# The closing arithmetic of a chunk of attention rows, moved from VectorE to GpSimd

## The chip, the cores and the metric

The kernel runs on one core of a Trainium2 chip. The metric is the device time of one execution in microseconds (us). Three runs of the kernel before took 2519.46, 2520.98 and 2521.91 us; the median is 2520.98 us. A separate execution was recorded by the profiler.

TensorE (PE in the rows, PEld for its weight loads), VectorE (DVE), ScalarE (ACT), GpSimd (POOL) and SyncE (SP, which issues the transfers) run their own instruction streams and meet only at semaphores. The names in brackets are used from here on. A semaphore is a counter; `wait_ge(s, n)` holds an engine's stream until the counter is at least n, and `.then_inc(s, 1)` raises it when the instruction has completed.

## The reference, cut to what matters

Four layers over x of shape 4096 x 128, each added to x: a filtered graph layer, a mixture of experts, graph attention with 8 heads, a second mixture of experts. The change lies in the attention:

```python
attn_logits = logit_parent[:, None, :] + logit_child[None, :, :]
attn_logits = jax.nn.leaky_relu(attn_logits, 0.2)
attn_logits = jnp.where(jnp.abs(adj_matrix)[..., None] != 0.0, attn_logits, 0.0)
attn_probs = jax.nn.softmax(attn_logits, axis=1)
out = jnp.einsum('ijh,jhc->ihc', attn_probs, node_feats)
```

For each row i and head h this is a quotient: a sum of weights times features over the nodes j, by the sum of the weights. A present edge has one of two exponentials as its weight (by the sign of the logit), an absent edge has exp(0), scaled by the row's maximum.

## The kernel before, in words

The attention's main block (the scope `rows`) works through the rows in 8 chunks of W = 512. A chunk has two halves, g = 0 and g = 1, of four heads each; a half has 32 steps, j = 0 to 31, one for each tile of 128 nodes.

In a step VectorE builds the 0/1 selection for two of the four heads (`below`, L1272: a `tensor_scalar` from SBUF to SBUF), ScalarE for the two others (L1234), VectorE masks all four with the edges (`pick`, L1284: a `tensor_tensor` on int32, both inputs in SBUF), and TensorE multiplies the four masks with the node values into `sel_ps` (L1179, four matmuls). Beside that TensorE has edge sums to do: in half 0 four matmuls a tile (L1149 three times, L1151), in half 1 three (L1160). They run LEAD = 4 tiles ahead of the step, five tiles at the start of a half, so that the last four steps of a half have none.

The masks lie in a ring of RING = 4 slots. VectorE's stream in iteration j is: `below(j + 1)`, which waits until TensorE has finished step j - 3; `pick(j)`; then whatever else is placed at this j. VectorE can so be up to three steps ahead of TensorE. ScalarE is held by the same ring. Between halves VectorE runs `take_sums` (L1293, four instructions), for which TensorE must have finished step 31; TensorE's next half does its edge sums meanwhile and then needs the four sums and the first `pick`.

Small matmuls go into one accumulator bank, `misc_ps`, by turns: the gathered sums of half 0 of a chunk (event FIRST, at j = 5 of half 1), those of half 1 (event TAIL, at j = 5 of the next chunk's half 0), and the bound of the rows (event BOUND, at j = 13 of half 0).

The closing arithmetic of chunk c - 1 (`finish`, L1302) is run by VectorE in half 0 of chunk c, one part at each of the iterations j = 10 to 17, 19 and 20 (`FINISH_AT`, L1335). Part 0 adds the numerators from the bank to `zsum` (`take_num`, L1299). Part 1 multiplies the two halves of `total` by the first scale (L1311, twice) and `absent` by the second (L1313); part 2 multiplies `hole_sum` (L1317); part 3 adds both (L1321, 128x1024); parts 4 to 7 take the reciprocals of the denominators in quarters (L1326, 128x128); part 8 multiplies (L1329); part 9 adds to x (L1333). Then SyncE stores x (L1084). The scales are prepared by VectorE at j = 18 (L1357, L1359, from the bank) and by ScalarE at j = 22 (L1251, L1253). The closing is done eight times: seven times in the loop `Fori(1, CHUNKS)`, and once after it (`after`, L1362), with nothing beside it. GpSimd has no instruction in this block. Elsewhere it works beside VectorE: in the mixtures of experts it splits the normed x (L733, L736), and in the staging of the weights it computes their low parts (L546).

Of the kernel before, what the change touches and what calls it, by code (L numbers as in the profile page):

```python
# [791 lines left out]
def attention(nc, x_dram, xn_dram, edges_dram, absent_dram, feats_dram, u_dram, w_t, bias, a_parent, a_child,  # L792
# [18 lines left out]
    with Scope(nc, "attn") as s:  # L811
# [210 lines left out]
        def event(c, e):  # L1022

            return c * EVENTS + e

        with Scope(nc, "rows") as t:
# [34 lines left out]
            with nc.Block() as block:  # L1061
# [138 lines left out]
                def _(act):  # L1200
# [24 lines left out]
                    def run(c, tail):  # L1225
                        for g in range(2):
                            n = c * 2 + g
                            act.wait_ge(u_in[g], c * 16 + 16)
                            for j in range(TILES):
# [17 lines left out]
                                if j in (12, 16, 20, 24):  # L1247
                                    make_rho(n, g, (j - 12) // 4)
                                if g == 0 and j == 22:
                                    act.wait_ge(misc_taken, event(c, BOUND) * 2 + 2)  # L1250
                                    nc.scalar.activation(scales_i[:, 0, :], scales_i[:, 0, :], ACT.Exp,  # L1251
                                                         scale=0.2).then_inc(scales_ready, 1)
                                    nc.scalar.activation(scales_i[:, 1, :], scales_i[:, 1, :], ACT.Exp,  # L1253
                                                         scale=-1.0).then_inc(scales_ready, 1)
# [6 lines left out]
                    act.wait_ge(big_ready, 1)  # L1261
                    each_chunk(act, run, after)

                @block.vector
                def _(dve):
# [30 lines left out]
                    def take_num(c, e, g):  # L1296
                        rows = slice(g * 64, g * 64 + 64)
                        dve.wait_ge(misc_mm, event(c, e) + 1)
                        nc.vector.tensor_tensor(total[rows, 0, :], misc_ps[rows, :], zsum[rows, :],  # L1299
                                                ALU.add).then_inc(misc_taken, 1)  # L1300

                    def finish(c, part):  # L1302
                        done = (c - 1) * FINAL
                        if part == 0:
                            take_num(c, TAIL, 1)
                        elif part == 1:
                            dve.wait_ge(misc_taken, event(c, TAIL) * 2 + 2)
                            dve.wait_ge(scales_ready, c * 2)
                            dve.wait_ge(x_in, c * 32)
                            for nd in range(2):  # L1310
                                nc.vector.tensor_tensor(total[:, nd, :], total[:, nd, :], scales_i[:, 0, :],  # L1311
                                                        ALU.mult).then_inc(final, 1)
                            nc.vector.tensor_tensor(both[:, 1, :], absent[:, :], scales_i[:, 1, :],  # L1313
                                                    ALU.mult).then_inc(final, 1)
                        elif part == 2:
                            dve.wait_ge(hole_taken, c + 1)
                            nc.vector.tensor_tensor(both[:, 0, :], hole_sum[:, :], scales_i[:, 1, :],  # L1317
                                                    ALU.mult).then_inc(final, 1)
                        elif part == 3:
                            dve.wait_ge(final, done + 4)  # L1320
                            nc.vector.tensor_tensor(total[:, :, :], total[:, :, :], both[:, :, :],  # L1321
                                                    ALU.add).then_inc(final, 1)
                        elif part in (4, 5, 6, 7):
                            quarter = slice((part - 4) * (W // 4), (part - 3) * (W // 4))
                            dve.wait_ge(final, done + 5)
                            nc.vector.reciprocal(total[:, 1, quarter], total[:, 1, quarter]).then_inc(final, 1)  # L1326
                        elif part == 8:
                            dve.wait_ge(final, done + 9)
                            nc.vector.tensor_tensor(total[:, 0, :], total[:, 0, :], total[:, 1, :],  # L1329
                                                    ALU.mult).then_inc(final, 1)  # L1330
                        else:
                            dve.wait_ge(final, done + 10)
                            nc.vector.tensor_tensor(x[:, :], x[:, :], total[:, 0, :], ALU.add).then_inc(x_ready, 1)  # L1333

                    FINISH_AT = (10, 11, 12, 13, 14, 15, 16, 17, 19, 20)  # L1335

                    def run(c, tail):
                        for g in range(2):
# [3 lines left out]
                            for j in range(TILES):  # L1342
# [7 lines left out]
                                pick(c, g, j)  # L1350
                                if g == 0 and tail and j in FINISH_AT:
                                    finish(c, FINISH_AT.index(j))
                                if g == 1 and j == 10:
                                    take_num(c, FIRST, 0)
                                if g == 0 and j == 18:
                                    dve.wait_ge(misc_mm, event(c, BOUND) + 1)
# [5 lines left out]
                    def after(c):  # L1362
                        take_sums(c, 0, c * 2 - 1)
                        for part in range(10):
                            finish(c, part)

# [106 lines left out]
```

## Time and profile before

| | |
|---|---|
| median of three runs | 2520.98 us |
| the profiled execution | 2522.42 us, of which its span 2520.6 us |
| attention's rows block within the span | about 1010 to 2019 us |
| busy over the span | PE 2279.0, DVE 1896.4, ACT 1537.8, POOL 77.3 us |
| mean granted TensorE clock | 0.936 of full |

Times in rows are from the start of the span. A busy PE is not a PE at its peak, since the ends of matmuls are modelled; the starts show its pace. Idle time of an engine that others don't wait for costs nothing.

### The profile page before, as it was taken

What the parts mean: (1) busy time and instruction counts of PE and PEld (TensorE: products, weight loads), DVE (VectorE), ACT (ScalarE), POOL (GpSimd) and SP (SyncE); (2) the same over time, 40 slices, a digit from 0 to 9 for tenths busy, and PEclk for the clock granted to TensorE, in tenths of its full rate; (3) what the DMA queues carried; (4) which work ended last, traced back from release to release, by engine and by line L of the source; (5) the groups of instructions that cost most, each with busy time, mean ns of one, the idle gap of its engine ahead of it and who ended that gap; (6) DMA issues with size and microseconds to landing.
All of it is one profiled execution on the core that took longest, in us unless ns stands there. A gap on an engine that the chain in (4) does not pass through costs nothing. (4 is left out here: it accounts for less than half of the span.)

```text
span 2520.6 us, 32310 instructions
## 1 busy us (share of the span) xinstructions
PE 2279.0 (90%) x8832; PEld 1301.0 (52%) x8832; DVE 1896.4 (75%) x3118; ACT 1537.8 (61%) x2392; POOL 77.3 (3%) x43
## 2 busy tenths in 40 slices
PE   7999975899999851899999999999999875999999
PEld 2444423788888530344434444444444334777777
DVE  2788854677777536688888888888888726888888
ACT  2444431788888527686868686777777522555554
POOL 0000003000000000000000000000000012000000
PEclk8999985999999965899999999999999967999999
DMA  2788840321111021111111120202020123113110
GB/s 103 254 306 305 305 172 1 69 67 33 33 35 31 34 103 18 69 43 43 43 42 54 30 62 22 70 19 70 22 62 25 33 109 69 34 33 65 35 33 33
DMA packets 59508, 188.62 MB, mean 75 GB/s; under 512 B 5737, under 2 KB 6761, under 8 KB 49545
## 3 DMA queue, kind: packets, MB, share of 16 engines
q1 hardware_dynamic: 59426, 187.74, 25.0%
q14 instruction: 57, 0.47, 0.1%
q8 instruction: 25, 0.41, 0.1%
HBM read 160.05 MB, written 27.67 MB: 74 GB/s over the span
## 5 line engine op out<-in xcount | busy, mean ns | idle before, releaser
L1234 ACT ACTIVATE rows_picked<-rows_u,rows_big_gap 128x512 fp8e4<-128x512 f32 x1024 | 672.7, 712 | 264.9 <-PE rows_sel_ps L1179 239.6
L1272 DVE TENSOR_SCALAR rows_picked<-rows_u,attn_gap 128x512 fp8e4<-128x512 f32 x1024 | 445.2, 477 | 140.1 <-PE rows_sel_ps L1179 112.3
L1179 PE MATMUL rows_sel_ps<-rows_picked,attn_vz 128*102 128x512 fp8e4 x2048 | 528.1, 384 | 9.6 <-DVE rows_picked L1284 8.3
L750 DVE TENSOR_TENSOR ffn_hid_low<-ffn_hid,ffn_hid_high 128x512 fp32r<-128x512 f32 (+1 forms) x480 | 333.3, 707 | 114.7 <-ACT ffn_hid_high L706 108.9
L1284 DVE TENSOR_TENSOR rows_picked<-rows_picked,rows_edges 128x512 int32<-128x512 int32 x512 | 348.0, 682 | 7.0 <-ACT rows_picked L1234 7.0
L1179 PEld LDWEIGHTS rows_sel_ps<-rows_picked,attn_vz 128*102 128x102 bf16 x2048 | 238.5, 125 | 219.7 <-issue 72.7
L706 ACT CAST ffn_hid_high<-ffn_hid 128x512 fp32r<-128x512 f32 (+1 forms) x480 | 289.4, 621 | 16.3 <-DVE ffn_hid L782 16.3
L1149 PE MATMUL rows_z_ps<-rows_edges,attn_z_feats 128*128 128x512 fp8e4 x768 | 209.7, 382 | 60.1 <-DMA rows_scale_v<-scales 60.1
L717 ACT ACTIVATE ffn_hid<-ffn_up_ps,experts_bup 128x512 f32<-128x512 f32 x288 | 199.3, 696 | 69.0 <-PE ffn_up_ps L691 68.2
L296 PE MATMUL graph_feat_ps<-graph_sim,graph_g 128*128 128x512 f32 x512 | 232.9, 598 | 5.0 <-ACT graph_sim L327 5.0
L327 ACT ACTIVATE graph_sim<-graph_sim 128x2048 f32<-128x2048 f32 x64 | 122.3, 1911 | 159.0 <-DVE graph_sim L365 159.0
L720 ACT ACTIVATE ffn_hid<-ffn_up_ps 128x512 f32<-128x512 f32 (+1 forms) x192 | 114.6, 597 | 162.5 <-PE ffn_up_ps L691 162.5
L1160 PE MATMUL rows_f_ps<-rows_edges,attn_feats 128*128 128x512 fp8e4 x768 | 202.4, 379 | 0.0
L365 DVE SCALAR_TENSOR_TENSOR graph_sim<-graph_adj 128x2048 f32<-128x2048 f32 x64 | 146.5, 2290 | 49.4 <-PE graph_feat_ps L296 49.4
L782 DVE TENSOR_TENSOR ffn_hid<-ffn_hid,ffn_up_ps 128x512 f32<-128x512 f32 (+1 forms) x192 | 131.3, 685 | 58.5 <-ACT ffn_hid L720 52.3
L691 PE MATMUL ffn_up_ps<-ffn_xn_high,back_up_high 128*128 128x512 f32 (+1 forms) x384 | 152.1, 396 | 8.5 <-POOL ffn_xn_low L736 8.5
L296 PEld LDWEIGHTS graph_feat_ps<-graph_sim,graph_g 128*128 128x128 f32 x512 | 98.2, 192 | 107.7 <-issue 98.7
L691 PE MATMUL ffn_up_ps<-ffn_xn_low,back_up_high 128*128 128x512 f32 (+1 forms) x384 | 151.9, 396 | 0.0
L691 PE MATMUL ffn_up_ps<-ffn_xn_high,back_up_low 128*128 128x512 f32 (+1 forms) x384 | 151.5, 395 | 0.0
L1149 PEld LDWEIGHTS rows_z_ps<-rows_edges,attn_z_feats 128*128 128x128 bf16 x768 | 72.1, 98 | 151.9 <-issue 79.4
L691 PE MATMUL ffn_up_ps<-ffn_xn_high,experts_up_high 128*128 128x512 f32 x288 | 114.8, 398 | 8.5 <-POOL ffn_xn_low L736 8.5
L1160 PEld LDWEIGHTS rows_f_ps<-rows_edges,attn_feats 128*128 128x128 bf16 x768 | 74.6, 98 | 88.1 <-issue 6.1
(177 smaller groups left out, 2970.1 us busy)
## 6 DMA issues: line engine op xcount, KB each, us to landing
graph_adj<-adj SPq DMA_DIRECT2D x64, 1024.0 KB, 6.6
ffn_gates<-gates SPq DMA_DIRECT2D x16, 2048.0 KB, 14.5
rows_edges<-edges SPq DMA_DIRECT2D x35, 512.0 KB, 3.9
rows_u<-u SPq DMA_DIRECT2D x17, 1024.0 KB, 8.6
edges<-graph_edges SPq DMA_DIRECT2D x64, 256.0 KB, 3.5
staged_up<-up SPq DMA_DIRECT2D x1, 2728.0 KB, 13.3
staged_up<-up SPq DMA_DIRECT2D x1, 2304.0 KB, 9.1
staged_down<-down SPq DMA_DIRECT2D x1, 2304.0 KB, 12.8
```

Of the source, the lines that this page charges most:

```text
L296: last = nc.tensor.matmul(feat_ps[:, cc, :], g[:, j, :], sim[:, k % 2, u, :], start=j == 0, stop=j == TILES - 1)
L365: nc.vector.scalar_tensor_tensor(out=sim[:, k % 2, :, :], in0=adj[:, k % RING, :, :], scalar=0.0, in1=adj[:, k % RING, :, :], op0=ALU.max, ...
L691: last = nc.tensor.matmul(up_ps[i][0:widths[b], b, :], up[w][:, i, e, starts[b]:starts[b] + widths[b]], xn_part[m][:, cc, :], start=k == 0 ...
L706: nc.scalar.copy(hid_part[0][0:widths[b], q % 2, b, :], hid[0:widths[b], q % 2, b, :]).then_inc(high_ready, 1)
L717: nc.scalar.activation(to, src, ACT.Gelu, bias=bup[0:widths[b], e, b:b + 1]).then_inc(act_ready, 1)
L750: nc.vector.tensor_tensor(hid_part[1][at], hid[at], hid_part[0][at], ALU.subtract).then_inc(low_ready, 1)
L1149: nc.tensor.matmul(z_ps[:, :], z_feats[:, tile, part, :], edges[:, tile, :], start=first and part == 0, stop=final_ and part == 2)
L1160: last = nc.tensor.matmul(f_ps[:, :], feats[:, tile, part, :], edges[:, tile, :], start=first and part == 0, stop=final_ and part == 2)
L1179: last = nc.tensor.matmul(sel_ps[0:BOTH, i, :], vz[:, j, GROUP * g + i, :], picked[:, j % RING, i, :], start=first, stop=final_)
L1234: last = nc.scalar.activation(picked[:, j % RING, i, :], u[:, g, i, :], ACT.Relu, bias=big_gap[:, j, h:h + 1], scale=-BIG, saturate=False)
L1272: last = nc.vector.tensor_scalar(picked[:, j % RING, i, :], u[:, g, i, :], gap[:, j, h:h + 1], None, ALU.is_lt, saturate=False)
L1284: nc.vector.tensor_tensor(mask, mask, edges[:, j:j + 1, :].bitcast(I32).broadcast_to([P, GROUP, W // 4]), ALU.bitwise_and).then_inc(picked ...
```

## The change

The seven `tensor_tensor` of the closing go to GpSimd, which gets a stream of its own for them. VectorE keeps `take_num` and the four reciprocals. The two multiplications that need no numerators (`absent` and `hole_sum`) come first in GpSimd's stream. The reciprocals move from j = 14 to 17 to j = 24 to 27, the scales on VectorE from j = 18 to j = 20, with a wait for GpSimd's four multiplications, and those on ScalarE from j = 22 to j = 24. `take_num` of event FIRST now waits for `x_ready` itself.

```diff
-                                if g == 0 and j == 22:
+                                if g == 0 and j == 24:
                                     act.wait_ge(misc_taken, event(c, BOUND) * 2 + 2)
...
+                @block.gpsimd
+                def _(pool):
+                    def finish(c):
+                        done = (c - 1) * FINAL
+                        pool.wait_ge(scales_ready, c * 2)
+                        pool.wait_ge(x_in, c * 32)
+                        nc.gpsimd.tensor_tensor(both[:, 1, :], absent[:, :], scales_i[:, 1, :], ALU.mult).then_inc(final, 1)
+                        pool.wait_ge(hole_taken, c + 1)
+                        nc.gpsimd.tensor_tensor(both[:, 0, :], hole_sum[:, :], scales_i[:, 1, :], ALU.mult).then_inc(final, 1)
+                        pool.wait_ge(misc_taken, event(c, TAIL) * 2 + 2)
+                        for nd in (1, 0):
+                            nc.gpsimd.tensor_tensor(total[:, nd, :], total[:, nd, :], scales_i[:, 0, :],
+                                                    ALU.mult).then_inc(final, 1)
+                        pool.wait_ge(final, done + 4)
+                        nc.gpsimd.tensor_tensor(total[:, :, :], total[:, :, :], both[:, :, :], ALU.add).then_inc(final, 1)
+                        pool.wait_ge(final, done + 9)
+                        nc.gpsimd.tensor_tensor(total[:, 0, :], total[:, 0, :], total[:, 1, :], ALU.mult).then_inc(final, 1)
+                        pool.wait_ge(final, done + 10)
+                        nc.gpsimd.tensor_tensor(x[:, :], x[:, :], total[:, 0, :], ALU.add).then_inc(x_ready, 1)
+
+                    with pool.Fori(1, CHUNKS + 1) as c:
+                        finish(c)
...
                         dve.wait_ge(misc_mm, event(c, e) + 1)
+                        if e == FIRST:
+                            dve.wait_ge(x_ready, c + 1)
...
-                    def finish(c, part):
...
-                    FINISH_AT = (10, 11, 12, 13, 14, 15, 16, 17, 19, 20)
+                    def invert(c, quarter):
+                        at = slice(quarter * (W // 4), (quarter + 1) * (W // 4))
+                        dve.wait_ge(final, (c - 1) * FINAL + 5)
+                        nc.vector.reciprocal(total[:, 1, at], total[:, 1, at]).then_inc(final, 1)
...
-                                if g == 0 and tail and j in FINISH_AT:
-                                    finish(c, FINISH_AT.index(j))
+                                if g == 0 and tail and j == 10:
+                                    take_num(c, TAIL, 1)
+                                if g == 0 and tail and 24 <= j < 28:
+                                    invert(c, j - 24)
...
-                                if g == 0 and j == 18:
+                                if g == 0 and j == 20:
+                                    if tail:
+                                        dve.wait_ge(final, (c - 1) * FINAL + 4)
...
                         take_sums(c, 0, c * 2 - 1)
-                        for part in range(10):
-                            finish(c, part)
+                        take_num(c, TAIL, 1)
+                        for quarter in range(4):
+                            invert(c, quarter)
```

## Rows read from the trace of the kernel before

**Rows 1.** Windows: PE, PEld, DVE, ACT, POOL busy us (instructions), TensorE clock, DMA share, GB/s.

```profile
1200.00:1800.00 600.00, 592.62 (x2445) 267.38 (x2445) 520.65 (x1045) 447.38 (x696) 0.00 (x0) 1.00 0.16 44
```

**Rows 2.** Waits in 1200 to 1800 us: who for whom, total us, times, longest.

```profile
DVE rows_picked L1272 <- PE rows_sel_ps L1179: 64.0, 48, 5.1
PE rows_sel_ps L1179 <- DVE rows_picked L1284: 6.7, 10, 1.1
```

**Rows 3.** Timeline (start us, us, engine, line) of chunk 1, half 0, steps 7 to 12.

```profile
1160.32 1.07 PE L1179 MATMUL rows_sel_ps<-rows_picked,attn_vz 128*102 128x512 fp8e4 x4
...
1161.55 0.88 DVE L1272 TENSOR_SCALAR rows_picked<-rows_u,attn_gap 128x512 fp8e4<-128x512 f32 x2 [0.48 <-PE rows_sel_ps L1179]
...
1162.35 0.68 DVE L1284 TENSOR_TENSOR rows_picked<-rows_picked,rows_edges 128x512 int32<-128x512 int32 x1
...
1163.79 0.88 DVE L1272 TENSOR_SCALAR rows_picked<-rows_u,attn_gap 128x512 fp8e4<-128x512 f32 x2
...
1166.20 1.07 PE L1179 MATMUL rows_sel_ps<-rows_picked,attn_vz 128*102 128x512 fp8e4 x4
...
1170.12 1.07 PE L1179 MATMUL rows_sel_ps<-rows_picked,attn_vz 128*102 128x512 fp8e4 x4
```

**Rows 4.** Timeline of VectorE catching up: two iterations after the closing's last part.

```profile
1188.39 0.87 DVE L1272 TENSOR_SCALAR rows_picked<-rows_u,attn_gap 128x512 fp8e4<-128x512 f32 x2
...
1189.79 0.87 DVE L1272 TENSOR_SCALAR rows_picked<-rows_u,attn_gap 128x512 fp8e4<-128x512 f32 x2
```

**Rows 5.** VectorE's groups by line, 1000 to 2020 us: busy us, mean ns.

```profile
L1311 DVE TENSOR_TENSOR rows_total<-rows_total,rows_scales_i 128x512 f32<-128x512 f32 x16 | 10.3, 683 | 0.0
L1321 DVE TENSOR_TENSOR rows_total<-rows_total,rows_both 128x1024 f32<-128x1024 f32 x8 | 9.7, 1216 | 0.0
```

**Rows 6.** Timeline: a reciprocal and what follows it; TensorE's step 20.

```profile
1175.08 0.94 DVE L1326 RECIPROCAL rows_total<-rows_total 128x128 f32<-128x128 f32 x1
...
1175.94 0.78 DVE L1272 TENSOR_SCALAR rows_picked<-rows_u,attn_gap 128x512 fp8e4<-128x512 f32 x2
...
1186.67 1.07 PE L1179 MATMUL rows_sel_ps<-rows_picked,attn_vz 128*102 128x512 fp8e4 x4
```

**Rows 7.** Timeline of the end of half 0 and the start of half 1.

```profile
1200.39 4.76 PE L1179 MATMUL rows_sel_ps<-rows_picked,attn_vz 128*102 128x512 fp8e4 x20
...
1202.42 1.29 DVE L1284 TENSOR_TENSOR rows_picked<-rows_picked,rows_edges 128x512 int32<-128x512 int32 x2
1203.63 1.67 DVE L1272 TENSOR_SCALAR rows_picked<-rows_u,attn_gap 128x512 fp8e4<-128x512 f32 x4
...
1205.29 2.48 DVE L1293 TENSOR_TENSOR rows_sums<-rows_sel_ps,rows_rho 102x512 f32<-102x512 f32 x4
...
1208.76 1.20 PE L1179 MATMUL rows_sel_ps<-rows_picked,attn_vz 128*102 128x512 fp8e4 x4 [0.38 <-DVE rows_picked L1284]
```

**Rows 8.** GpSimd's two-input instruction of 128x512, VectorE idle: ns min/median/max, in 2100 to 2120 us.

```profile
L736 POOL TENSOR_TENSOR ffn_xn_low<-back_xn,ffn_xn_high x2: 1261/1270/1278, 2112.1 to 2114.1; 128x512 fp32r<-128x512 f32 x2
```

**Rows 9.** Timelines: VectorE pairs without and with GpSimd; a VectorE cast beside GpSimd.

```profile
592.39 1.30 DVE L750 TENSOR_TENSOR ffn_hid_low<-ffn_hid,ffn_hid_high 128x512 fp32r<-128x512 f32 x2 [0.40 <-ACT ffn_hid_high L706]
...
2212.70 1.87 POOL L736 TENSOR_TENSOR ffn_xn_low<-back_xn,ffn_xn_high 128x512 fp32r<-128x512 f32 x1 [0.18 <-POOL ffn_xn_high L733]
2212.74 2.38 DVE L750 TENSOR_TENSOR ffn_hid_low<-ffn_hid,ffn_hid_high 128x512 fp32r<-128x512 f32 x2
...
415.27 9.89 POOL L546 TENSOR_TENSOR experts_down_low<-staged_down,experts_down_high 128x4608 fp32r<-128x4608 f32 x1
...
418.02 7.28 DVE L565 CAST route_rank<-route_rank_i 128x256 f32<-128x256 int32 x1
```

**Rows 10.** Timeline of the last closing, after the loop.

```profile
2007.51 0.69 DVE L1299 TENSOR_TENSOR rows_total<-rows_misc_ps,rows_zsum 64x512 f32<-64x512 f32 x1 [6.54 <-PE rows_misc_ps L1136]
...
2012.03 3.39 DVE L1326 RECIPROCAL rows_total<-rows_total 128x128 f32<-128x128 f32 x4
...
2016.89 0.35 SPq L1084 DMA_DIRECT2D x<-rows_x  x1
```

More of the change, by code:

```diff
@@ L1298, in take_num @@
                         dve.wait_ge(misc_mm, event(c, e) + 1)
+                        if e == FIRST:
+                            dve.wait_ge(x_ready, c + 1)
                         nc.vector.tensor_tensor(total[rows, 0, :], misc_ps[rows, :], zsum[rows, :],
                                                 ALU.add).then_inc(misc_taken, 1)
-                    def finish(c, part):
[L1303 to L1333, printed above, removed]
```

## The prediction

> **What bounds the kernel now.** I read four views in this order: busy time by stretch, the waits, the timeline of one half, and the timeline of the last closing. In the middle of the attention's rows block TensorE is busy for 592.6 of 600 us at the full granted clock, VectorE for 520.7, ScalarE for 447.4, GpSimd not at all [rows 1]. A busy TensorE need not be at its peak, so the waits come next: VectorE stood still for TensorE for 64.0 us there, TensorE for VectorE only 6.7 us, in 10 waits [rows 2]; the one shown in rows 7 lies at the start of a half. The timeline says the same of a single step. TensorE starts the four matmuls of step 7 at 1160.32 us and those of step 12 at 1170.12: 1.96 us a step, the same while VectorE waits for it and while VectorE runs the closing arithmetic [rows 3]. VectorE's own iteration costs 1.40 us when nothing holds it [rows 4], so it regains 0.56 us a step and is then stopped by the ring of four. At full lead the pick of step 10 ends at 1163.03 and TensorE wants it at 1166.20; with 0.38 us from a pick's end to the matmul [rows 7], VectorE may be 2.8 us late in mid half before TensorE notices [rows 3]. So the closing runs in time that VectorE has to spare, and TensorE sets the pace.
>
> There is one place where VectorE has nothing to spare. The last four steps have no edge sums, so TensorE runs through steps 27 to 31 in 4.76 us (20 matmuls from 1200.39), while VectorE, held by the ring until step 27's matmuls are done, gives the last two picks at 1202.42 to 1203.71, goes on with four selections until 1205.30, and starts the sums at 1205.29. The next half's first step waits for them and for the first pick [rows 7]. Whatever delays VectorE between about 1198 and 1205 us delays the boundary by as much.
>
> **What is removed.** Per closing VectorE loses six 128x512 instructions of 0.683 us and one 128x1024 of 1.216 us: 5.31 us, in the loop 7 x 5.31 = 37.2 us [rows 5]. All of it lies under TensorE's pace, so I put its gain at 0. The cover is certain as long as the late steps don't have it. From the other side: could all of TensorE's waits for VectorE go, that would be 6.7 us over the five chunks that 600 us nearly hold, 1.4 us a chunk, but the one shown lies at a boundary, where nothing of the closing stands in either version.
>
> **What is added on GpSimd.** Its undisturbed two-input instruction of 128x512 takes 1.26 us [rows 8]; 9.89 us for 4608 columns gives about 2.15 ns a column and so 2.36 us for 128x1024, an estimate [rows 9]. Per closing: 6 x 1.26 + 2.36 = 9.9 us. By itself this is hidden. The price lies in what it does to VectorE. Two VectorE instructions, each with two SBUF inputs, take 1.30 us alone and 2.38 us when a GpSimd instruction of the same kind runs beside them: VectorE lost 1.08 us, and the GpSimd instruction took 1.87 instead of 1.26, so each stood still for the other. A cast of 128x256 with one SBUF input, started at 418.02 inside a 9.89 us GpSimd instruction, ended at 425.30, 0.14 us after the latter's end at 425.16: it was stopped for all of it [rows 9]. The pick has two SBUF inputs. The selection has one and goes from SBUF to SBUF, as the cast did; a pair of them needs 0.79 us, 0.39 us for 512 columns, which is faster than the picks' 0.61. I take both as stoppable. No row shows GpSimd against these two, so the loss per 128x512 instruction is bounded by 0 and 1.26 us; I take 1.08, the nearest row, and 2.36 - 0.18 = 2.2 for the 128x1024 one (bounds 0 and 2.36).
>
> The Trainium skill has a rule on this ("SBUF — State Buffer", section "Who interferes with whom"): VectorE in a two-port mode, or with two SBUF inputs, and GpSimd exclude each other for a whole instruction, and whoever comes second is fully blocked. The cast's row agrees. Taken to the letter the loss would be the whole 1.26 and 2.36 us, which gives the dear variant below instead of the forecast.
>
> Now the stretches of one chunk.
>
> (a) *The two early multiplications.* They wait for x_in, whose landing no row here fixes, but which is asked for at the chunk's start. By step 6 VectorE is at full lead, and behind step 5 TensorE's gathered sums give it a pause of 5.1 us, the longest wait [rows 2]: 2.2 us lost, below its 2.8 us. 0; were a third instruction's time lost too, at most 0.5.
>
> (b) *Two multiplications and the addition, behind take_num.* VectorE resumes at 1163.79 [rows 3]. To the end of the pick of step 12 it needs 2 x 1.40 + 0.07 = 2.87 us, and 1.08 + 1.08 + 2.2 = 4.36 us are lost if all three get in before that pick: 1171.02. TensorE wants step 12 at 1170.12, and the pick must end up to 0.38 earlier: late by 0.9 to 1.3 us. I take 1.1. It recovers afterwards at 0.56 us a step.
>
> (c) *The scales at j = 20.* The same two instructions as at j = 18; the new wait finds its four multiplications done some 15 us before. Behind it on VectorE stands iteration 21. 0. ScalarE's two exponentials at j = 24 fall to an engine that is busy for 447 of 600 us [rows 1]. 0. The reordered store and the load of u behind it in SyncE's queue move by some 2 us, and the load is wanted only after the whole of half 1. 0.
>
> (d) *Reciprocals at j = 24 to 27.* A reciprocal takes 0.86 us of VectorE's time [rows 6]. In iteration 24 VectorE starts when step 21 is done, 1186.67 + 1.96 + 1.23 = 1189.86 (1.23 us from the matmuls' start to VectorE's, rows 3 and 6). Four iterations of 1.40 + 0.86 end at 1198.90, three of 1.40 at 1203.10, the last pick 0.68 later: 1203.78, against 1203.71 before. The later place uses up all the lead, at no cost by itself: 0.1 us.
>
> (e) *GpSimd's multiplication and addition behind the last reciprocal.* Both get ready after 1198.9, between picks 28 and 31, where VectorE has nothing to spare: 2 x 1.08 = 2.16 us, all of it on the boundary. With (d) 2.2 us.
>
> Sum of a chunk: 1.1 + 2.2 = 3.3 us, seven times 23.1 us.
>
> **The last closing** has nothing beside it. From take_num's end at 2008.20 to x it took 8.7 us [rows 10]. Now: 0.15 for the semaphore, 1.26 + 1.2 for the multiplications (those of `both` are done before), 0.2 + 2.36 for the addition, 0.1 + 3.39 for the reciprocals, 0.1 + 1.26 + 0.2 + 1.26: 11.5 us. On the path, +2.8 us (bounds: +2 with gaps of 0.05, +4 with the multiplications at their 1.87 us).
>
> In all +25.9 us on the profiled execution's 2522.4 us. That lies 1.4 us above the median of 2520.98, to which I add the same: 2547 us.
>
> **The rivals.**
>
> *No collision.* The selection and the pick don't meet GpSimd. For it: no row has these two instructions beside it. Against it: both rows that have something like them. Then only the end counts: +2.8, 2524 us. Chance 0.12.
>
> *GpSimd gives way.* It gets in only when VectorE pauses. For it: in the rows the second of the two VectorE instructions may not yet have been waiting when GpSimd got in. Then (b) costs nothing, since at full lead VectorE pauses 0.48 us each step, and of (e) the multiplication falls into the sums, which read one input from the accumulator, and the addition meets the first picks of the next half: 1.08 a chunk, 7.6 + 2.8 = 10.4, 2531 us. Chance 0.15.
>
> *The dear variant.* Full 1.26 and 2.36 us: (b) gives 1163.79 + 2.87 + 4.88 + 0.38 - 1170.12 = 1.8, (e) 2.5, together 4.3 a chunk, 30.1 + 2.8: 2554 us. Chance 0.15.
>
> *Faster.* VectorE has 5.3 us less a chunk and might arrive at the half boundary earlier, so that TensorE's 1.4 us of waits a chunk go: it decides if VectorE can start the sums before 1205.29. That is 7 x 1.4 - 2.8 = 7 us less, 2514 us. Against it: the ring lets the last picks go no earlier than step 27's end, whatever VectorE saved, and the sums need step 31. Chance 0.03.
>
> **How the numbers follow.** The forecast, 2547 us, has 0.55; cheap or late collisions make 0.15, the dear ones 0.15, none 0.12, faster 0.03. Under 0.2% or 5 us, which is about what the measurement can tell, lies the case without collision: same 0.12. Slower 0.85, faster 0.03. The range runs from 2523, just under the end's cost alone, to 2559, above the dear variant; either end leaves out less than one in ten.
>
> **What would show it.** In the changed kernel the picks and selections beside GpSimd should last up to 1.1 us longer than their 0.68 and 0.48; TensorE should wait for picks near step 12 and near steps 28 to 31 of half 0 of chunks 1 to 7, the latter about 2 us; the distance from chunk to chunk should grow by 3.3 us; the last closing should take 11.5 us. Unlengthened picks beside GpSimd and an unchanged distance would refute it; so would a wait whose cause is ScalarE or a transfer.

## The result: 20.5 us slower, at two places of each chunk

The changed kernel takes 2540.72 us (median; 2540.45 to 2542.39), the kernel before 2520.23 us in the same comparison. The ratio is 1.0082, with a 95% interval of 1.0064 to 1.0099. Forecast were 2547 us.

The windows of the profile after, with the columns of [rows 1], for the same stretch in the middle of the rows block, and then, as in [rows 2], who waited for whom there.

```profile
1200.00:1800.00 600.00, 581.12 (x2392) 260.99 (x2391) 525.91 (x991) 438.65 (x681) 52.34 (x34) 1.00 0.16 44
```

```profile
DVE rows_picked L1295 <- PE rows_sel_ps L1179: 58.4, 39, 4.9
PE rows_sel_ps L1179 <- DVE rows_picked L1307: 18.5, 30, 1.5
```

TensorE is busy for 11.5 us less of 600 at the same granted clock, and it waits for VectorE's picks 30 times instead of 10, for 18.5 us instead of 6.7 us. VectorE is busy for 525.9 us where it had been for 520.7, although it has lost 5.3 us of work a chunk: being stopped counts as being busy. A chunk takes 125.9 us instead of 123.2 (mean of the six distances between the starts of the sums at the end of half 0). (The selection is L1295 here, the pick L1307.)

The first place, in chunk 1 behind the taking of numerators (timeline of the kernel after; start, duration, engine, line). It answers to [rows 3].

```profile
1160.91 0.69 DVE L1324 TENSOR_TENSOR rows_total<-rows_misc_ps,rows_zsum 64x512 f32<-64x512 f32 x1
...
1161.63 1.89 DVE L1295 TENSOR_SCALAR rows_picked<-rows_u,attn_gap 128x512 fp8e4<-128x512 f32 x2
1161.68 2.97 POOL L1275 TENSOR_TENSOR rows_total<-rows_total,rows_scales_i 128x512 f32<-128x512 f32 x2 [10.70 <-DVE rows_total L1324]
...
1163.45 1.75 DVE L1307 TENSOR_TENSOR rows_picked<-rows_picked,rows_edges 128x512 int32<-128x512 int32 x1
...
1164.73 2.67 POOL L1278 TENSOR_TENSOR rows_total<-rows_total,rows_both 128x1024 f32<-128x1024 f32 x1
...
1165.12 2.96 DVE L1295 TENSOR_SCALAR rows_picked<-rows_u,attn_gap 128x512 fp8e4<-128x512 f32 x2
...
1168.00 0.68 DVE L1307 TENSOR_TENSOR rows_picked<-rows_picked,rows_edges 128x512 int32<-128x512 int32 x1
...
1168.83 1.04 PE L1179 MATMUL rows_sel_ps<-rows_picked,attn_vz 128*102 128x512 fp8e4 x4 [0.79 <-DVE rows_picked L1307]
```

These lines show three VectorE groups that are too long: a pair of selections of 1.89 us (0.88 alone), a pick of 1.75 (0.68 alone), a pair of 2.96 beside the 128x1024 addition. Together they lose 4.2 us. GpSimd needs no pause of VectorE to get in: its addition begins inside the pick and takes 2.67 us instead of 2.34 alone, while VectorE goes from the pick to the next selection without a gap. TensorE, whose step before started at 1166.01, would have started step 12 at 1167.97 and starts it at 1168.83: 0.86 us late.

The second place, the end of the same half. It answers to [rows 7].

```profile
1197.28 1.79 DVE L1295 TENSOR_SCALAR rows_picked<-rows_u,attn_gap 128x512 fp8e4<-128x512 f32 x2
1197.44 1.35 POOL L1280 TENSOR_TENSOR rows_total<-rows_total 128x512 f32<-128x512 f32 x1 [30.03 <-DVE rows_total L1330]
...
1198.87 1.32 POOL L1282 TENSOR_TENSOR rows_x<-rows_x,rows_total 128x512 f32<-128x512 f32 x1
1198.99 1.75 DVE L1307 TENSOR_TENSOR rows_picked<-rows_picked,rows_edges 128x512 int32<-128x512 int32 x1
1199.07 1.07 PE L1179 MATMUL rows_sel_ps<-rows_picked,attn_vz 128*102 128x512 fp8e4 x4
...
1200.89 1.04 PE L1179 MATMUL rows_sel_ps<-rows_picked,attn_vz 128*102 128x512 fp8e4 x4 [0.76 <-DVE rows_picked L1307]
...
1202.28 1.04 PE L1179 MATMUL rows_sel_ps<-rows_picked,attn_vz 128*102 128x512 fp8e4 x4 [0.35 <-DVE rows_picked L1307]
...
1203.67 1.90 PE L1179 MATMUL rows_sel_ps<-rows_picked,attn_vz 128*102 128x512 fp8e4 x8 [0.36 <-DVE rows_picked L1307]
...
1205.72 2.49 DVE L1316 TENSOR_TENSOR rows_sums<-rows_sel_ps,rows_rho 102x512 f32<-102x512 f32 x4
```

From step 27's matmuls to the sums it is 1205.72 - 1199.07 = 6.65 us; before it was 1205.29 - 1200.39 = 4.90 [rows 7]. So the boundary is 1.75 us late. The waits are the same within 0.02 us in all seven chunks, but for chunk 5, whose first place has a wait of 1.46 us instead of 0.80. There the two multiplications run back to back, and the addition meets the pick of step 11, one step sooner, before VectorE has regained the 0.56 us of that step:

```profile
1664.84 3.01 DVE L1295 TENSOR_SCALAR rows_picked<-rows_u,attn_gap 128x512 fp8e4<-128x512 f32 x2
1664.89 2.68 POOL L1275 TENSOR_TENSOR rows_total<-rows_total,rows_scales_i 128x512 f32<-128x512 f32 x2 [13.62 <-DVE rows_total L1324]
...
1667.64 2.40 POOL L1278 TENSOR_TENSOR rows_total<-rows_total,rows_both 128x1024 f32<-128x1024 f32 x1
1667.77 2.83 DVE L1307 TENSOR_TENSOR rows_picked<-rows_picked,rows_edges 128x512 int32<-128x512 int32 x1
```

**The balance over the profiled execution** (2538.8 us span against 2520.6, 18.2 us more; the medians lie 20.5 apart, because the profiled execution of the kernel before is 2.2 us above its median). I split it at GpSimd's reduction in the stage before the rows block (930.5 us before, 928.5 after) and at the issue of the last store of x3.

| | before | after | difference |
|---|---|---|---|
| to the reduction | 930.5 | 928.5 | -2.0 |
| reduction to last store | 1086.4 | 1109.0 | +22.6 |
| last store to the end | 503.7 | 501.3 | -2.4 |

The first line varies from 928.5 to 932.9 over the thirteen kernels profiled here, whatever they change, so I count it as chance. The 22.6 us are 18.5 in the loop up to the last of the seven late boundaries, 1.7 in the last half, and 2.4 in the last closing. From the two places one would expect 7 x (0.86 + 1.75) + 0.7 (chunk 5) = 19.0 for the loop; the missing 0.5 us stays open. The last closing, which answers to [rows 10]:

```profile
2010.76 1.77 POOL L1270 TENSOR_TENSOR rows_both<-rows_absent,rows_scales_i 128x512 f32<-128x512 f32 x1 [55.03 <-DMA rows_absent<-absent]
...
2013.95 1.04 PE L1179 MATMUL rows_sel_ps<-rows_picked,attn_vz 128*102 128x512 fp8e4 x4 [0.96 <-DVE rows_picked L1307]
2015.62 1.04 PE L1179 MATMUL rows_sel_ps<-rows_picked,attn_vz 128*102 128x512 fp8e4 x4 [0.63 <-DVE rows_picked L1307]
...
2025.72 0.69 DVE L1324 TENSOR_TENSOR rows_total<-rows_misc_ps,rows_zsum 64x512 f32<-64x512 f32 x1 [6.54 <-PE rows_misc_ps L1136]
...
2037.52 0.35 SPq L1084 DMA_DIRECT2D x<-rows_x  x1
```

From the taking of numerators to the store 11.80 us against 9.38: +2.4. The 1.7 us ahead of it were not forecast: the two early multiplications, which are hidden near step 6 in the loop, fall here on the last steps of the last half, where VectorE has nothing to spare (0.96 + 0.63 us of waits).

One thing between the sums and the closing differs without any edit. TensorE gathers the last sums with eight matmuls (L1133) after an idle time of 2.6 us. They take 5.40 us both before and after, but between 3.70 and 7.09 us in other runs: 7.09 in a kernel below (library) that has the same instructions there as the kernel before. In the kernel before the granted clock is 0.50 of full there (1.2 instead of 2.4 GHz, windows from 2002 to 2005 us); in the run with 3.70 it stays at 1.00.

```profile
2003.00:2004.00 1.00, 1.00 (x3) 0.36 (x2) 0.00 (x0) 0.00 (x0) 0.00 (x0) 0.50 0.00 0
```

So a stretch that ends at the last store can differ by up to 3.4 us by this alone, and the distance from chunk to chunk is the cleaner measure of what happens in the loop.

### The profile page after: what moved, and what is told of

Same layout as the page of the kernel before. It is cut to its first block and busy times, and to the rows that moved or that the text cites. A ratio compares the mean times of both kernels' runs of the same rounds, so it can differ in the third digit from the quotient of the medians.

```text
span 2538.8 us, 32362 instructions
## 1 busy us (share of the span) xinstructions
PE 2279.5 (90%) x8832; PEld 1299.2 (51%) x8832; DVE 1914.1 (75%) x3062; ACT 1539.5 (61%) x2392; POOL 165.1 (7%) x99
## 5 line engine op out<-in xcount | busy, mean ns | idle before, releaser
L1295 DVE TENSOR_SCALAR rows_picked<-rows_u,attn_gap 128x512 fp8e4<-128x512 f32 x1024 | 485.1, 516 | 134.9 <-PE rows_sel_ps L1179 107.1
L1307 DVE TENSOR_TENSOR rows_picked<-rows_picked,rows_edges 128x512 int32<-128x512 int32 x512 | 367.1, 719 | 7.1 <-ACT rows_picked L1234 7.1
## 6 DMA issues: line engine op xcount, KB each, us to landing
staged_up<-up SPq DMA_DIRECT2D x1, 2728.0 KB, 13.3
```

Of the source, the lines that this page charges most:

```text
L1295: last = nc.vector.tensor_scalar(picked[:, j % RING, i, :], u[:, g, i, :], gap[:, j, h:h + 1], None, ALU.is_lt, saturate=False)
L1307: nc.vector.tensor_tensor(mask, mask, edges[:, j:j + 1, :].bitcast(I32).broadcast_to([P, GROUP, W // 4]), ALU.bitwise_and).then_inc(picked ...
```

## The experiments

My theory: a GpSimd instruction stops VectorE's selections and picks while it runs, and this costs time only where VectorE's lead of the ring is used up. Rivals: the new places of the reciprocals and scales cost by themselves; GpSimd's work costs by its amount, wherever it stands. In the texts on record "before" is at about 2521 us. The mean distances from chunk to chunk in all thirteen traces:

| kernel | us a chunk |
|---|---|
| before; hoist; library; rank_first; kinds | 123.24; 123.24; 123.33; 123.29; 123.23 |
| after | 125.92 |
| tiny | 123.28 |
| one_late; one_mid | 124.22; 123.21 |
| early | 124.27 |
| paced; paced_lastdve | 124.42; 124.37 |
| spread | 123.30 |

**tiny: the same instructions, 8 columns wide.** It leaves out the other columns of the closing arithmetic.

```diff
-    nc.gpsimd.tensor_tensor(both[:, 1, :], absent[:, :], scales_i[:, 1, :], ALU.mult)
+    nc.gpsimd.tensor_tensor(both[:, 1, 0:8], absent[:, 0:8], scales_i[:, 1, 0:8], ALU.mult)
     (the six others alike)
```

> The changed kernel with all seven GpSimd instructions cut from 512 (or 1024) to 8 columns a row; the other columns of the closing arithmetic are left out. Order, waits, reciprocals at steps 24 to 27 and scales at step 20 stay. Collision (GpSimd stops VectorE for as long as it runs): the waits of TensorE near step 12 and near steps 28 to 31 go, so the distance between chunks falls from 125.9 to about 123.1 us; the last closing gets shorter by some 6 us; in all about 2540.7 - 20 - 6 = 2515 us. Placement (the late reciprocals and the new waits cost, not the collision): the distance stays at about 125.9 us and only the 6 us go: 2535 us.

Measured 2515.47 us (ratio to before 0.998, 0.997 to 0.9989). TensorE's waits for VectorE from 1262 to 2000 us are 8.2 us in 12 waits, as in the kernel before (8.0 in 12), against 22.1 in 36 after:

```profile
PE rows_sel_ps L1179 <- DVE rows_picked L1307: 8.2, 12, 1.1
```

With all waits and places kept and only the length of GpSimd's instructions gone, the loop's cost is gone: 123.28 us a chunk. The placement rival falls.

**one_late and one_mid: one instruction, two places.** The kernel before with one GpSimd addition of 128x512 a chunk on data of its own.

```diff
+    nc.gpsimd.memset(spare[:, :, :], 0.0).then_inc(spare_used, 1)
+    pool.wait_ge(spare_used, 1)
+    with pool.Fori(1, CHUNKS) as c:
+        pool.wait_ge(spare_used, c)
+        pool.wait_ge(step_mm, c * 2 * TILES + (27 + 1 + RING))    # one_mid: 21
+        nc.gpsimd.tensor_tensor(spare[:, 0, :], spare[:, 0, :], spare[:, 1, :], ALU.add).then_inc(spare_used, 1)
```

> The kernel before with one added GpSimd addition of 128x512 a chunk, on data that nothing else uses, released when TensorE has finished step 27 of half 0; seven of them. Collision: each delays VectorE's last selection or pick by 1.1 us and with it the half boundary, 7 x 1.1 = 7.7 us, and by moving GpSimd's code switch out of the routing stage behind the attention some 3 us are won: 2525 us, and the picks beside it last up to 1.1 us longer. GpSimd gives way: no pick is longer, 2517 us.

> The same single GpSimd addition a chunk in the kernel before, but released after step 21. Collision, hidden by the ring's lead: a selection or pick beside it is 1.1 us longer as in the late one, and nothing of it shows in the time: 2517 us (the 3 us of the code switch are won here too), so 7.7 us less than the late one. If the collision costs wherever it is: both the same, 2525 us.

Measured 2526.71 us for the late one (1.0021, 1.0012 to 1.0031), 2517.59 for the middle one (0.9988, 0.9978 to 0.9997). From the reduction to the last store it is 1093.2 us in the late one, 1086.2 in the middle one, 1086.4 before: 7.0 us, 1.0 a chunk (the gathering took 5.40 us in all three). The medians lie 9.1 us apart, but the late kernel's ten executions spread from 2523.21 to 2532.23 us, and I don't know why. Late (timeline, chunk 2; the selection is L1283, the pick L1295, the matmul L1181):

```profile
1324.81 1.26 POOL L1273 TENSOR_TENSOR rows_spare<-rows_spare 128x512 f32<-128x512 f32 x1 [123.04 <-PE rows_sel_ps L1181]
1324.89 1.86 DVE L1283 TENSOR_SCALAR rows_picked<-rows_u,attn_gap 128x512 fp8e4<-128x512 f32 x2 [0.48 <-PE rows_sel_ps L1181]
1326.67 1.28 DVE L1295 TENSOR_TENSOR rows_picked<-rows_picked,rows_edges 128x512 int32<-128x512 int32 x2
1327.50 1.90 PE L1181 MATMUL rows_sel_ps<-rows_picked,attn_vz 128*102 128x512 fp8e4 x8 [1.05 <-DVE rows_picked L1295]
```

Middle:

```profile
1311.79 1.62 POOL L1273 TENSOR_TENSOR rows_spare<-rows_spare 128x512 f32<-128x512 f32 x1 [121.71 <-PE rows_sel_ps L1181]
1311.81 1.89 DVE L1283 TENSOR_SCALAR rows_picked<-rows_u,attn_gap 128x512 fp8e4<-128x512 f32 x2
```

The collision is the same, 1.0 us on a pair of selections; one becomes a wait of TensorE of 1.05 us, the other nothing. This pair of runs shows the theory most directly. The middle lines also show that GpSimd does not wait for a pause: VectorE has none there, and GpSimd's instruction takes 1.62 us instead of 1.26, about as much longer as one selection lasts, and then stops the other one. (In the late lines VectorE had just paused for 0.48 us, so they don't decide this.)

**kinds: which GpSimd instructions do it.** One execution of the kernel before with four kinds of GpSimd instruction in half 0.

```diff
+    (after step 0)  nc.gpsimd.memset(spare[:, 0, :], 0.0)
+    (after step 2)  nc.gpsimd.tensor_copy(spare[:, 0, :], spare[:, 1, :])
+    (after step 21) nc.gpsimd.tensor_tensor(spare[:, 0, :], spare[:, 0, :], spare[:, 1, :], ALU.add)
+    (after step 24) nc.gpsimd.tensor_tensor(spare[:, 0, 0:64], spare[:, 0, 0:64], spare[:, 1, 0:64], ALU.add)
```

> The kernel before with four added GpSimd instructions in half 0 of chunks 1 to 7, on data of their own: a memset of 128x512 released by step 0, a copy of 128x512 by step 2, an addition of 128x512 by step 21, an addition of 128x64 by step 24. Read from it: which VectorE instructions beside each are longer. Exclusive interface, as I hold it: selections (one input, SBUF to SBUF, at over one element a cycle) are stopped by all of them; picks (two inputs) by the copy and the additions, perhaps not by the memset, which reads nothing; the small addition stops them for 0.2 us at most. If only GpSimd's two-input instructions did it, memset and copy would leave all at 0.48 and 0.68 us. The time is not the point; about 2520 us.

```profile
1264.38 1.23 DVE L1292 TENSOR_SCALAR rows_picked<-rows_u,attn_gap 128x512 fp8e4<-128x512 f32 x2
1264.65 0.68 POOL L1273 MEMSET rows_spare<- 128x512 f32 x1 [69.69 <-PE rows_sel_ps L1181]
...
1268.58 0.89 POOL L1276 COPY rows_spare<-rows_spare 128x512 f32<-128x512 f32 x1 [3.25 <-PE rows_sel_ps L1181]
1268.92 1.23 DVE L1292 TENSOR_SCALAR rows_picked<-rows_u,attn_gap 128x512 fp8e4<-128x512 f32 x2
...
1317.17 0.98 POOL L1282 TENSOR_TENSOR rows_spare<-rows_spare 128x64 f32<-128x64 f32 x1 [4.27 <-PE rows_sel_ps L1181]
1317.29 0.68 DVE L1304 TENSOR_TENSOR rows_picked<-rows_picked,rows_edges 128x512 int32<-128x512 int32 x1
1317.89 0.93 DVE L1292 TENSOR_SCALAR rows_picked<-rows_u,attn_gap 128x512 fp8e4<-128x512 f32 x2
```

The memset and the copy lengthen the selections beside them from 0.88 to 1.23 us: a GpSimd instruction with one input, or none, stops them too, for less. The addition of 64 columns lasted 0.98 us because it waited for the pick, and cost VectorE 0.06 us. The pick never stood beside the memset, so whether a memset stops it stays open. The copy began inside a pick in six chunks and took 0.88 to 0.89 us; in chunk 1, where VectorE paused, it took 0.61: it waited for the pick. The execution took 2517.34 us.

**early: the late pair moved to where there is lead.**

```diff
-    if g == 0 and tail and 24 <= j < 28: invert(c, j - 24)
+    if g == 0 and tail and 19 <= j < 23: invert(c, j - 19)
     (VectorE's scales at j = 17 instead of 20, ScalarE's at 22 instead of 24)
```

> The changed kernel with the reciprocals at steps 19 to 22 instead of 24 to 27, VectorE's scales at step 17 instead of 20 and ScalarE's at step 22 instead of 24. GpSimd's work is the same, but its last two instructions now fall into steps 22 to 26, where VectorE can be 2.8 us late. Collision at a tight place: of 2.6 us a chunk only the 0.8 us near step 12 stay, 7 x 1.75 = 12 us less than the changed kernel: 2528.5 us. GpSimd's work costs wherever it stands: 2541 us.

Measured 2534.02 us, with an unusual spread (2529.63 to 2536.09 in four runs; ratio 1.0054, 1.0037 to 1.0071). The profiled execution is the 2529.63 one. Its trace agrees with the expectation: in chunk 2 the only listed wait in mid half is that of 0.80 us at 1295.71 (a further 0.2 us is lost at 1318.28), and the distance from chunk to chunk is 1.65 us shorter than in the changed kernel, against 1.75 forecast. Reduction to last store takes 1095.8 us, 13.3 less than in the changed kernel, of which 1.7 are the shorter gathering (3.70 us). The median is 5.5 us above the forecast of 2528.5. Why other executions take up to 6 us more I can't say; none of them has a trace.

**paced and paced_lastdve: GpSimd's work in single doses.** The second also has VectorE do the closing after the loop.

```diff
+    def after_step(c, j):
+        pool.wait_ge(step_mm, c * 2 * TILES + (j + 1 + RING))
     (second multiplication: after_step 10; addition in two halves: 12 and 14; last addition: 21)
```

> The early version (reciprocals at steps 19 to 22, scales at 17 and 22), and GpSimd's instructions in the loop are spread: the second multiplication waits for step 10, the addition is split into two of 128x512 that wait for steps 12 and 14, the last addition waits for step 21. Collision, hidden if it comes in small doses: each costs VectorE 1.1 us, which it regains in two steps, so no wait of TensorE but those at the half boundaries; the distance between chunks is 123.1 us as before. The last closing stays on GpSimd, +2.4 us against before, and the code switch gives -3.0: 2520.5 us. If GpSimd's work costs by its amount, as in the early version: about 2530 us.

> The paced version with the last closing, after the loop, on VectorE, the two multiplications that need no numerators first. The loop as in the paced one; the last closing 2.4 us shorter than on GpSimd and 1.3 more for the two that go ahead: 2520.5 - 3.7 = 2516.8 us. If relieving VectorE of 5.3 us a chunk were worth anything, it would be less than the hoist version run beside it; by my account both are equal.

Measured 2531.61 us (1.0037, 1.0022 to 1.0051) and 2525.26 us (1.0012, 1.0003 to 1.0022). I had missed by 11 and 8 us. The first place was gone, but a wait of 1.1 us stood at step 23 of each chunk:

```profile
1312.27 0.95 DVE L1341 RECIPROCAL rows_total<-rows_total 128x128 f32<-128x128 f32 x1
...
1313.13 1.80 DVE L1306 TENSOR_SCALAR rows_picked<-rows_u,attn_gap 128x512 fp8e4<-128x512 f32 x2
1313.30 1.35 POOL L1289 TENSOR_TENSOR rows_total<-rows_total 128x512 f32<-128x512 f32 x1 [12.94 <-DVE rows_total L1341]
...
1314.86 1.77 DVE L1318 TENSOR_TENSOR rows_picked<-rows_picked,rows_edges 128x512 int32<-128x512 int32 x1
...
1316.77 1.04 PE L1179 MATMUL rows_sel_ps<-rows_picked,attn_vz 128*102 128x512 fp8e4 x4 [1.11 <-DVE rows_picked L1318]
```

I had counted doses of 1.1 us two steps apart and forgotten what VectorE does itself there. Half of the addition (1.0), the scales (1.33) and four reciprocals (0.86 each) are 5.8 us in six steps that give back 3.4, and the two collisions come on top. The pick of step 23 ends at 1316.63; at full lead it would have ended at 1312.4, and it may be 2.8 to 3.0 us late. That is the same account of the lead, done properly. The remaining distance of the first, reduction to last store 1098.9 us, is 12.5 us above the kernel before: 7 x 1.18 = 8.3 in the loop, the rest the closing on GpSimd (2.6) and the collision ahead of it (1.7).

**spread: the account done properly.**

```diff
-    (addition: 12 and 14; reciprocals at j = 19 to 22; last multiplication at once; last addition: 21)
+    (addition: 12 and 13; reciprocals at j = 18 to 21; last multiplication: 20; last addition: 22)
```

> The paced_lastdve version waited 1.1 us a chunk for VectorE at step 23: the last part of the addition, the scales, four reciprocals and GpSimd's last two instructions came within eight steps. Here the addition's halves wait for steps 12 and 13 (the second falls into the pause of step 13), the reciprocals stand at 18 to 21, the last multiplication waits for step 20 and the last addition for step 22. By the ring's account VectorE is never over 2.6 us late and has its full lead back at step 28: no wait in mid half, distance between chunks 123.1 us, 2525.3 - 7 x 1.1 = 2517.6 us, the same as the hoist version (2518.4) although VectorE does 5.3 us a chunk less. If GpSimd's 9.9 us a chunk cost by themselves: 2525 us as before the change of places.

Measured 2518.70 us (0.9987, 0.9978 to 0.9996), 6.6 us less than paced_lastdve. TensorE's waits are back at those of the half boundaries (chunks 2 to 7):

```profile
PE rows_sel_ps L1179 <- DVE rows_picked L1317: 8.3, 12, 1.2
```

A chunk takes 123.30 us, as in the kernel before. Reduction to last store takes 1086.4 us, with the gathering at 7.03 us; in hoist it is 1084.4 with the gathering at 5.40. So all of GpSimd's 9.9 us a chunk can be hidden, and VectorE's relief of 5.3 us a chunk is worth nothing: the time is that of hoist, below, where VectorE does all of it. The rival by amount falls.

**library and hoist: the 2.4 us behind the last store.**

```diff
+    nc.gpsimd.memset(spare[:, :, 0:8], 0.0).then_inc(spare_used, 1)
+    pool.wait_ge(spare_used, 1)
+    nc.gpsimd.tensor_tensor(spare[:, 0, 0:8], spare[:, 0, 0:8], spare[:, 1, 0:8], ALU.add).then_inc(spare_used, 1)
     (hoist: in the last closing both[:, 1] and both[:, 0] are computed ahead of take_num)
```

> The kernel before with one GpSimd memset and one addition of 128x8 at the start of the rows block, on data of their own. Code switch theory: GpSimd changes its code there instead of in the routing stage behind the attention, where in the kernel before its first instruction started 6.9 us after the block's other engines; its low parts end earlier and VectorE's cast, which they block, with them: the stage from the last store of attention to the end takes 500.7 instead of 503.7 us: 2518 us. If the 3 us came from something else in the changed kernel: 2521 us.

> The library version, and in the last closing VectorE does the two multiplications that need no numerators before it takes the numerators, in its wait for TensorE's gathered sums. 1.3 us less than the library version: 2516.7 us.

Measured 2519.29 us (0.9991, 0.9981 to 1.0001: not told from no change) and 2518.44 us (0.9989, 0.9979 to 0.9998). From the last store to the end it is 501.6 and 501.0 us, and 499.5 to 502.0 in all twelve kernels in which GpSimd has an instruction in the rows block, against 503.7 in the one without, of which there is one trace. In the kernel before, the routing stage behind the attention begins like this, while the same stage of the changed kernel has both starts at 2084.92:

```profile
2063.50 4.74 ACT L536 CAST back_up_high<-staged_up 128x5456 fp32r<-128x5456 f32 x1 [16.45 <-PEq L73]
...
2070.36 0.45 POOL L542 IOTA route_rank_i<- 128x256 int32 x1 [1139.48 <-issue]
```

GpSimd is 6.9 us late there, and in the kernel before two configuration instructions (MODIFY_POOL_CONFIG) stand at that line. In library they stand at the added addition instead, which starts only 12.2 us after the memset ahead of it:

```profile
1012.76 0.19 POOL L1270 TENSOR_TENSOR rows_spare<-rows_spare 128x8 f32<-128x8 f32 x1 [12.17 <-issue]
```

I take this for a change of GpSimd's code after the reduction, though the profile doesn't say what is loaded. What is shown is that the delay, and the two instructions with it, move to the first GpSimd instruction behind the reduction that isn't a memset, and in the rows block nobody waits for it. VectorE's cast of the ranks, blocked by GpSimd's low parts, then takes 5.20 us instead of 8.20 in the changed kernel. The net gain of 2.4 us in the profile is no larger than the spread of the other twelve, and library's time doesn't confirm it by itself; that the moved delay makes the 2.4 is likely and not shown. Library missed its forecast by 1.3 us, hoist by 1.7.

**rank_first: who is blocked in routing.** The hoist version, with this cast ahead of the wait for the logits.

```diff
+    dve.wait_ge(ranked, 1)
+    done(nc.vector.tensor_copy(rank[:, :, :], rank_i[:, :, :]))
     dve.wait_ge(logits, 1)
```

> The hoist version (as before, with GpSimd's code switch moved and two multiplications of the last closing ahead), and in both routing stages VectorE makes its cast of the ranks before it waits for the logits, so not beside GpSimd's low parts. If GpSimd blocked only this cast, both stages would be 7 and 5 us shorter: 2505 us. If it blocks every VectorE instruction with two inputs in SBUF too, the product of probabilities three instructions later is stopped until GpSimd is done, and only the reduction and the reciprocal are won, 1 us in each stage: 2514.7 us. I expect the latter.

Measured 2517.55 us (0.9979, 0.9969 to 0.9989), faster than the kernel before and, among the kernels with the full arithmetic and more than one timed execution, the lowest median, though one_mid (2517.59) and hoist can't be told from it. I had expected 2514.7. That is far from the 2505 us of the other reading, in which only the cast is blocked, and the trace says why. The cast takes 0.29 us, and the block passes to the product with two inputs in SBUF, 0.42 us when alone; the reduction and the reciprocal between them run freely beside GpSimd (first routing stage):

```profile
414.31 9.90 POOL L546 TENSOR_TENSOR experts_down_low<-staged_down,experts_down_high 128x4608 fp32r<-128x4608 f32 x1
...
418.20 0.35 DVE L568 RECIPROCAL route_total<-route_total 128x32 f32<-128x32 f32 x1
418.58 5.90 DVE L569 TENSOR_TENSOR route_prob<-route_prob,route_total 128x256 f32<-128x256 f32 x1
```

## Why the prediction was right, and where it was off

- *What bounds.* Right. TensorE sets the pace, and 5.3 us a chunk taken from VectorE gave nothing (spread against hoist).
- *The price of a collision.* I took 1.08 us from the experts' rows; selections and picks lose 0.91 to 1.07 beside 128x512, and 2.1 beside 128x1024 against my 2.2. "No collision" is refuted by one_late, "GpSimd gives way" by one_mid and by the first place of the changed kernel, where GpSimd gets in without a pause of VectorE.
- *(a)* Right in the loop: no wait. Wrong for the closing after the loop, which I called free of collisions: there the same two multiplications meet the last steps of the last half, 1.7 us.
- *(b)* Forecast 1.1 (0.9 to 1.3), measured 0.86 in six chunks and 1.5 in one. The three stops are 4.2 us instead of 4.36, and from the pick's end (1168.68) to the matmul it is 0.15 us here, not up to 0.38.
- *(c), (d)* Right: tiny keeps both and has no wait in mid half. SyncE's store of x moves much further than the 2 us that I named, from 1187.10 to 1200.22 in chunk 1, and costs nothing either.
- *(e)* Forecast 2.2 (with (d)), measured 1.75. The two stops are 0.91 + 1.07 = 1.98 us instead of 2.16. The other 0.2 us is lead that (d) had put at nothing. Without the stops VectorE would reach its last selections before the boundary at 1202.06 - 1.98 = 1200.08, but the ring frees the slot only when step 27 is done, 1199.07 + 1.23 = 1200.30. It would have stood 0.22 us there anyway, and 1.98 - 0.22 = 1.76.
- *Last closing.* Forecast +2.8, measured +2.4: GpSimd's addition took 2.34 us and its pair of multiplications 2.48.
- *Not forecast*: -2.4 us behind the attention, likely from GpSimd's moved delay (above), and -2.0 us ahead of it by chance of one execution.

The sum was 25.9 us; the loop brought 18.5 instead of 23.1, and a chunk grew by 2.7 us, not by 3.3. In the end it was 22.6 in the block less the 2.4 behind it. The mechanism was forecast; that the total came as near as it did owes something to luck, since an unforecast 1.7 and an unforecast -2.4 us nearly cancel, and the loop's shortfall of 4.6 is most of the distance between 25.9 and 20.5.

The rule of the Trainium skill ("SBUF — State Buffer", section "Who interferes with whom") says that a GpSimd instruction that reads SBUF and a VectorE one with two SBUF inputs exclude each other, that a VectorE one in a two-port mode and any of GpSimd do too, and that VectorE's other instructions with one SBUF input don't collide. This case agrees in kind. Stopped are those with two SBUF inputs (the product of 5.90 us, the picks) and two fast one-input kinds (the cast, 0.29 us for 256 columns, and the selections, 0.39 us for 512), while the reciprocal beside GpSimd keeps its 0.35 us. In size the block is almost complete, but it counts only from VectorE's arrival. In one_late the selection arrives 0.08 us after GpSimd's start, with 1.18 us of its 1.26 to come, and VectorE loses 0.98. The cast of rows 9 has 7.14 us to come and loses 6.99 of them (0.29 alone), the product 5.63 and loses 5.48. So VectorE loses what is left of GpSimd's instruction less 0.15 to 0.2 us, which is why the dear variant came out too dear.

## What to carry to other kernels

Work moved off an engine that isn't the bound buys nothing; ask what it collides with at its new place. GpSimd beside VectorE costs VectorE about 1 us for each 128x512 instruction that meets a kind it stops, more than the 0.68 us that VectorE needs for it itself, so this move raises VectorE's load. Keep an account of the lead of the engine behind a ring (what each step gives back, what each extra takes), with the engine's own extras in it, and keep extras away from the steps where the paced engine speeds up; there even 1 us shows in full.

## What the runs showed of the hardware

- A VectorE instruction stopped by GpSimd counts as busy: the pick's mean rose from 0.68 to 0.72 us and the selection's from 0.477 to 0.516 over the whole block, without any more work.
- A single small GpSimd addition (128x8) put into an earlier stage takes 6.9 us of delay (with its MODIFY_POOL_CONFIG) out of a later one; a VectorE cast there got 3.0 us shorter, and the stretch behind the last store 2.4 us, within the spread of single traces.
- An instruction of VectorE that arrives while GpSimd's is running loses what is left of it less 0.15 to 0.2 us (0.98 of 1.18, 5.48 of 5.63, 6.99 of 7.14).
- GpSimd gets in between two instructions of a VectorE that never pauses (one_mid, 1311.79).
- After an idle time of 2.6 us, the same eight matmuls took 5.40 us in one execution, with the granted clock at 0.50 for some 3 us of it, 3.70 in another with it at 1.00 throughout, and 7.09 in a third.
- A memset of 128x512 on GpSimd, which reads nothing, lengthened a pair of selections by 0.35 us.
